# Stacking the single-field chunk's high and low parts, with a new order of pair kinds, in a recommender kernel

### What is the reference?

```python
e = jnp.stack([tbl_f[ids[:, f]] for f in range(39)], axis=1)   # (1024, 39, 16)
x0 = xk = e
for idx, (W, b) in enumerate(((w0, b0), (w1, b1), (w2, b2))):  # w0 (39, 39, 128); w1, w2 (39, 64, 128)
    z = relu(jnp.einsum('bhd,bkd,hks->bsd', x0, xk, W) + b[None, :, None])
    if idx != 2:
        xk = z[:, :64, :]
        direct.append(z[:, 64:, :])
    else:
        direct.append(z)
z = jnp.sum(jnp.concatenate(direct, axis=1), axis=-1)          # (1024, 256)
h = jnp.concatenate([z, dense_ctx], axis=1)
h = relu(h @ W_top1 + b_top1)
h = relu(h @ W_top2 + b_top2)
y = h @ W_top3
```

### Which lines change?

Field 3 gets a chunk of its own (pair 1, second chunk), with its rows in both partition halves and the same weights in both; before, the single field was in the last chunk. In that chunk the lower half keeps the high part and VectorE overwrites the upper half with the low part, so that two matmuls, by w_high and by w_low, replace three; both run in the low step, and the high tile is held until then. VectorE's subtraction for this pair becomes two instructions of 512 columns, the second on 64 partitions. The kinds of the pairs and the places of the gathers are new: layer 1 has 4 W, 4 P and 2 D (before 3, 4 and 3), layer 2 has 2 W, 5 P and 3 D as before, in another order. The copies of x0 that precede the spread are made by four DMAs a tile in place of two.

```diff
--- before.py
+++ after.py
@@ -28,13 +28,16 @@
 QUAD = 4
 QUADS = CHUNKS // QUAD
 QUAD_RING = 5
+STACKED = 1
+FIRST_QUAD = QUAD * 2 - 1
+TURNED_STEP = FIELDS - 1
 GATHER = 128
 GATHERS = OWN_ROWS * SAMPLES // GATHER
 GATHERED_RING = 4
 AHEAD = 3
 
-KINDS = {1: "PDPDPDPWWW", 2: "WPDPWPDPDP"}
-GATHERS_BEHIND = {1: {6: 7}, 2: {1: 1, 3: 1, 5: 1}}
+KINDS = {1: "WDPDPWPWPW", 2: "WDPDPWPDPP"}
+GATHERS_BEHIND = {1: {4: 1, 6: 1, 8: 5}, 2: {2: 1, 4: 1, 6: 1}}
 LAG = 3
 VECTOR_LAG = 2
 ALL = [(la, j) for la in (1, 2) for j in range(PAIRS)]
@@ -46,6 +49,12 @@
 BATCH_MAX = max(b - a for a, b in BATCHES) * SAMPLES
 HALVES = HID1 // 256
 DENSE_PARTS = HID1 // 128
+
+
+def field_of(quad, half, i):
+    if quad == 0:
+        return i if half == 0 else FIRST_QUAD - 1 - i
+    return FIRST_QUAD + 2 * QUAD * (quad - 1) + QUAD * half + i
 
 
 def of_kind(la, kinds):
@@ -258,9 +267,13 @@
 
                 half = COPIES // 2
                 for a in range(2):
-                    start = rows_of(k, QUAD * a, SCRATCH_ROWS)
-                    quads = bass.AP(start.tensor, start.offset, [[0, half], [2 * QUAD * COLS, QUADS], [1, QUAD * COLS]])
-                    sp.dma_start(x0c[k, :, half * a:half * (a + 1), :].rearrange("q n c -> n q c"), quads).then_inc(s_copied[k % 4], 16)
+                    mine = x0c[k, :, half * a:half * (a + 1), :]
+                    start = rows_of(k, field_of(0, a, 0), SCRATCH_ROWS)
+                    quad = bass.AP(start.tensor, start.offset, [[0, half], [COLS if a == 0 else TURNED_STEP * COLS, QUAD], [1, COLS]])
+                    sp.dma_start(mine[0].rearrange("n (r c) -> n r c", r=QUAD), quad).then_inc(s_copied[k % 4], 16)
+                    start = rows_of(k, field_of(1, a, 0), SCRATCH_ROWS)
+                    quads = bass.AP(start.tensor, start.offset, [[0, half], [2 * QUAD * COLS, QUADS - 1], [1, QUAD * COLS]])
+                    sp.dma_start(mine[1:].rearrange("q n c -> n q c"), quads).then_inc(s_copied[k % 4], 16)
 
             def spread(k, q):
 
@@ -270,7 +283,7 @@
                 if tile >= 0:
                     sp.wait_ge(s_prod[2], PAIRS * tile + 2 * quad + 2)
                 if q == 0:
-                    sp.wait_ge(s_copied[k % 4], 2 * 16 * (k // 4 + 1))
+                    sp.wait_ge(s_copied[k % 4], 4 * 16 * (k // 4 + 1))
                 copies = x0c[k, q, :, :].unsqueeze(1)
                 r = (QUADS * k + q) % QUAD_RING
                 sp.dma_start(x0_rows[:, r, :, :].rearrange("p c s -> p (c s)"),
@@ -392,7 +405,7 @@
                 else:
                     pe.wait_ge(s_high[la], high_done(k, la, j))
                     i = of_kind(la, "PD").index(j)
-                    for n in range(2):
+                    for n in range(1 if j == STACKED else 2):
                         moving = high_of(k, la, j)[:, n, :]
                         nc.tensor.matmul(z, w_high[la][:, 2 * i + n, :], moving, start=(j == 0 and n == 0), stop=False)
                         last = nc.tensor.matmul(z, w_low[la][:, 2 * i + n, :], moving, start=False, stop=False)
@@ -407,8 +420,13 @@
                 pe.wait_ge(*low_done(k, la, j))
                 i = of_kind(la, "PD").index(j)
                 for n in range(2):
-                    last = nc.tensor.matmul(z, w_high[la][:, 2 * i + n, :], low_of(k, la, j)[:, n, :],
-                                            start=False, stop=(ends and n == 1))
+                    if n == 1 and j == STACKED:
+                        both = high_of(k, la, j)[:, 1, :]
+                        nc.tensor.matmul(z, w_high[la][:, 2 * i + 1, :], both, start=False, stop=False)
+                        last = nc.tensor.matmul(z, w_low[la][:, 2 * i + 1, :], both, start=False, stop=ends)
+                    else:
+                        last = nc.tensor.matmul(z, w_high[la][:, 2 * i + n, :], low_of(k, la, j)[:, n, :],
+                                                start=False, stop=(ends and n == 1))
                 last.then_inc(s_mm[la], 1)
 
             def columns_of(b):
@@ -531,8 +549,15 @@
                 before = user_before(SPLIT, LOW_RING, k, (la, j))
                 if before:
                     dve.wait_ge(s_mm[before[1]], step_done(before[0], before[1], "low", before[2]))
-                nc.vector.tensor_tensor(low_of(k, la, j), product_of(k, la, j), high_of(k, la, j).bitcast(f32),
-                                        ALU.subtract).then_inc(s_low_vector[la], 1)
+                if j == STACKED:
+                    nc.vector.tensor_tensor(low_of(k, la, j)[:, 0, :], product_of(k, la, j)[:, 0, :],
+                                            high_of(k, la, j)[:, 0, :].bitcast(f32), ALU.subtract)
+                    upper = high_of(k, la, j)[HALF:SIZE, 1, :]
+                    nc.vector.tensor_tensor(upper, product_of(k, la, j)[HALF:SIZE, 1, :], upper.bitcast(f32),
+                                            ALU.subtract).then_inc(s_low_vector[la], 1)
+                else:
+                    nc.vector.tensor_tensor(low_of(k, la, j), product_of(k, la, j), high_of(k, la, j).bitcast(f32),
+                                            ALU.subtract).then_inc(s_low_vector[la], 1)
 
             def pair_products(k):
 
@@ -622,7 +647,10 @@
                 act.wait_ge(s_prod[la], PAIRS * k + j + 1)
                 before = user_before(SPLIT, HIGH_RING, k, (la, j))
                 if before:
-                    act.wait_ge(s_mm[before[1]], step_done(before[0], before[1], "first", before[2]))
+                    if before[2] == STACKED:
+                        act.wait_ge(s_mm[before[1]], step_done(before[0], before[1], "low", before[2]))
+                    else:
+                        act.wait_ge(s_mm[before[1]], step_done(before[0], before[1], "first", before[2]))
                     act.wait_ge(*low_done(*before))
                 nc.scalar.activation(high_of(k, la, j), product_of(k, la, j), ACT.Copy).then_inc(s_high[la], 1)
 
@@ -734,8 +762,8 @@
 
 def chunks_of(w, la):
 
-    full = np.concatenate([w, np.zeros((2 * CHUNKS - FIELDS, HALF, SIZE), w.dtype)])
-    full = full.reshape(QUADS, 2, QUAD, HALF, SIZE).transpose(1, 3, 0, 2, 4).reshape(128, PAIRS, 2 * SIZE)
+    fields = np.array([[[field_of(q, half, i) for half in range(2)] for i in range(QUAD)] for q in range(QUADS)])
+    full = w[fields.reshape(CHUNKS, 2)].transpose(1, 2, 0, 3).reshape(128, PAIRS, 2 * SIZE)
     return [full[:, of_kind(la, kinds), :].reshape(128, -1) for kinds in ("PD", "W")]
 
 
```

### What does the profiler show before the change?

How to read it: one execution, slowest core, us unless ns; L and a number is a source line. 1 busy time by engine, 2 the same in 40 slices (tenths; PEclk the granted TensorE clock), 3 DMA queues, 4 the chain that set the end, 5 groups by cost and what they waited for, 6 DMA issues and landing times.

```text
span 1264.3 us, 12570 instructions
## 1 busy us (share of the span) xinstructions
PE 1213.5 (96%) x4164; PEld 777.7 (62%) x4164; DVE 1123.1 (89%) x974; ACT 679.7 (54%) x782; POOL 994.8 (79%) x612
## 2 busy tenths in 40 slices
PE   3899999999999999999999999999999999999997
PEld 1466666666656666666666666666665666666665
DVE  2589999999988999999997999999998899999973
ACT  2365555556644556555555555555654456655543
POOL 6688888888876988888886888888886698885552
PEclk9899999999999999999999999999999999999998
DMA  7977766676665775776666576667665577677310
GB/s 224 341 290 287 263 230 236 249 285 240 230 224 176 279 279 200 271 273 238 231 232 237 215 259 229 239 250 284 241 231 218 178 282 264 220 267 266 116 59 1
DMA packets 82322, 295.03 MB, mean 233 GB/s; under 512 B 11583, under 2 KB 21567, under 8 KB 56528
## 3 DMA queue, kind: packets, MB, share of 16 engines
q1 hardware_dynamic: 72016, 291.58, 61.9%
q0 software_dynamic: 10240, 2.64, 2.2%
HBM read 291.55 MB, written 52.24 MB: 272 GB/s over the span
## 4 chain that ended last, share of the span: by engine, by line
PE 61%; DVE 21%; issue 7%; ACT 4%; DMA 3%; POOL 2%; DVEq 0%; SPq 0%; ACTq 0%; POOLq 0%
PE z_ps L390 22%; PE z_ps L373 14%; DVE kept L524 11%; PE z_ps L410 8%; PE z_ps L397 8%; PE z_ps L398 7%; DVE low L534 6%; DVE passing_ps L524 4%; ACT high L627 4%; DMA x_rows<-x0c 2%; POOL gathered L332 2%; PE spare_ps L440 1%; PE spare_ps L430 1%; PE spare_ps L431 1%; DMA x0t<-x0t 1%
## 5 line engine op out<-in xcount | busy, mean ns | idle before, releaser
L343 POOL TENSOR_TENSOR low<-kept,high 128x1024 fp32r<-128x1024 f32 x288 | 688.9, 2409 | 172.0 <-ACT high L627 138.1
L524 DVE TENSOR_TENSOR kept<-x_rows,z_ps 128x1024 f32<-128x1024 f32 x448 | 532.9, 1213 | 56.0 <-ACT z_ps L630 53.0
L397 PE MATMUL z_ps<-high,w_high 128*128 128x512 f32 x960 | 406.1, 423 | 22.7 <-ACT high L627 21.5
L627 ACT ACTIVATE high<-kept 128x1024 fp32r<-128x1024 f32 x288 | 305.4, 1060 | 226.6 <-DVE kept L524 217.9
L398 PE MATMUL z_ps<-high,w_low 128*128 128x512 f32 x960 | 379.5, 395 | 0.0
L332 POOL DMA_INDIRECT gathered<-in_table,index_sb x320 | 305.7, 955 | 83.4 <-issue 67.7
L410 PE MATMUL z_ps<-low,w_high 128*128 128x512 f32 x960 | 349.4, 446 | 0.0
L390 PE MATMUL z_ps<-kept,w_whole 128*128 128x512 f32 x640 | 301.4, 593 | 2.8 <-DVE kept L524 2.8
L534 DVE TENSOR_TENSOR low<-passing_ps,high 128x1024 fp32r<-128x1024 f32 x192 | 234.3, 1220 | 27.9 <-ACT high L627 16.5
L397 PEld LDWEIGHTS z_ps<-high,w_high 128*128 128x128 f32 x960 | 181.6, 189 | 112.4 <-ACT high L627 57.1
L410 PEld LDWEIGHTS z_ps<-low,w_high 128*128 128x128 f32 x960 | 181.0, 189 | 90.9 <-issue 61.2
(11 more groups left out here) (24 smaller groups left out, 167.6 us busy)
## 6 DMA issues: line engine op xcount, KB each, us to landing
x_rows<-x0c SPq DMA_DIRECT2D x160, 1024.0 KB, 5.2
right_sb<-x0t SPq DMA_DIRECT2D x31, 1792.0 KB
x0c<-x0t SPq DMA_DIRECT2D x64, 640.0 KB, 9.3
left_sb<-x0t SPq DMA_DIRECT2D x96, 80.0 KB
x0t<-x0t SPq DMA_DIRECT2D x32, 234.0 KB, 3.0
gathered<-in_table,index_sb POOLq DMA_INDIRECT x320
x0t<-gathered SPq DMA_DIRECT2D x32, 80.0 KB, 2.9
kept<-in_w_split SPq DMA_DIRECT2D x1, 1024.0 KB, 9.9
```

The source lines that it names most:

```text
L343: nc.gpsimd.tensor_tensor(low_of(k, la, j), product_of(k, la, j), high_of(k, la, j).bitcast(f32), ALU.subtract).then_inc(s_low_gpsimd[la], 1)
L397: nc.tensor.matmul(z, w_high[la][:, 2 * i + n, :], moving, start=(j == 0 and n == 0), stop=False)
L524: nc.vector.tensor_tensor(product_of(k, la, j), rows, xk, ALU.mult).then_inc(s_prod[la], 1)
L627: nc.scalar.activation(high_of(k, la, j), product_of(k, la, j), ACT.Copy).then_inc(s_high[la], 1)
```

### How fast was the old version?

| | |
|---|---|
| time, median of 3 runs | 1267.77 us (1267.07 to 1268.83) |
| profiled execution | 1266.16 us, span 1264.3 us |
| granted TensorE clock, mean | 0.992 |
| TensorE matmul busy | 1213.5 us, 96%, 4164 instructions |
| VectorE busy | 1123.1 us, 89%, 974 |
| GpSimd busy | 994.8 us, 79%, 612 |
| ScalarE busy | 679.7 us, 54%, 782 |
| chain that ended last | PE 61%, DVE 21%, issue 7%, ACT 4%, DMA 3%, POOL 2% |

### What happened to the run time?

The edit hardly moved the run time (+0.22%).

The changed kernel takes 1269.35 us (median of 20 runs, 1267.31 to 1272.26) against 1266.92 us for the kernel before (20 runs): ratio 1.0022, interval 1.0015 to 1.0029. It is slower by 0.2%; the forecast was 24 us faster. The profiled execution took 1268.82 us, span 1267.0 us.

A forecast was written before the change was run, and what follows sets the result against it. TensorE was taken to set the pace, VectorE close behind, with about 1.0 us of waiting in each 36.24 us tile. A period near 35.5 us saves 0.75 us x 32 = 24 us: 1244 us, range 1230 to 1264.

The forecast's parts named there:

- The gain of an ordinary tile: Whole tile: period falls from 36.24 us to near 35.5 us with 0.3 to 0.4 us of waiting left, 0.75 us gained.
- the price of subtracting the stacked pair in halves: VectorE, stacked pairs: the two subtractions, now in halves, cost back an estimated 0.1 to 0.2 us a tile.
- VectorE's total against TensorE's: Work in one tile: VectorE falls from 35.1 to about 34.1 us, below TensorE's 35.1 us.
- The D pair that layer 1 lost: Layer 1: one D pair fewer frees VectorE of one subtraction of 1.22 us.
- TensorE alone gains nearly nothing: TensorE's matmuls in a tile: two more unsplit chunks add 1.72 us, eight fewer matmuls save 1.83 us, gaining 0.1 us.
- The other side: End of layer 2: TensorE waits one whole GpSimd subtraction a tile, time near 1310 us; chance of slower 0.09.

### Why was the prediction wrong?

**The main cause of the outcome.** The step that failed first: the prediction worked out one ordinary tile and multiplied its gain by 32, as if all tiles were alike. In three of the 32 tiles the top MLP of a batch runs inside layer 2, and there the new order costs 3.7 to 4.9 us a tile, 12.6 us together, which is more than the 9.6 us that the other tiles won. The old order of kinds in layer 2 had a W pair (unsplit, plain fp32) at pair 4, counted from 0, just where ScalarE stops for the MLP's first relu and layer 0's relus; a W pair needs no rounding, so TensorE worked on while ScalarE was away. The change puts a P pair there, which ScalarE has to round first. Its product is ready at 364.3 us, but its rounding stands in ScalarE's queue behind those relus and starts at 370.25; TensorE is idle for 3.88 us, and then falls to the lower of its two clock levels for a while (granted clock 0.66 over the next 5.1 us, 0.51 in the middle 2.9 us of them). Two runs show that this is the cause. With only that rounding moved ahead of the relus, in those tiles alone, they fell from 50.3 to 51.5 us to 44.7 and the kernel took 1250.61 us, 1.4% less than the kernel before. With a W pair put back at pair 4 instead they took 46.0 us and the kernel 1254.24 us. Without the stacked chunk but with the new order they still took 51 to 52 us with the same gap of 3.89 us, so the stacking (the single-field chunk's high and low parts in two partition halves, two matmuls in place of three) is not what makes them long.

The result is about 26 us from the forecast. Some 15 us of that stand in the three MLP tiles, 12.6 us lost where 2.3 were to be won, and some 9 us in the 26 ordinary ones, which won 0.39 us each in place of 0.75.

That ScalarE keeps to the order of its queue, though the operand of a later instruction has been ready for six microseconds, is what the trace shows (product at 364.28, rounding at 370.25). The Trainium skill, PSUM — Partial Sum Buffer, section Engine vs sequencer instructions, says that the queues of ScalarE, VectorE and GpSimd are strict FIFO. The trace agrees. The lower clock shows in matmul pairs 0.43 us apart ahead of the gap and 0.85 us behind it. The Trainium skill, TensorE: Matmul & The Clock Gate, section What's actually happening, has the clock gated to 1.2 or 2.4 GHz by how busy TensorE has been recently. The trace agrees, in that the clock fell behind the idle stretch. The stop itself is 4.05 us and the lower clock 1.76 us of the 5.8 us that the moved rounding gave back in such a tile.

**The gain of an ordinary tile: right in sign, twice too large.** Forecast 0.75 us, measured 0.39 us (36.27 to 35.88). The term that was mis-sized is the price of subtracting the stacked pair in halves.
- It was set at 0.1 to 0.2 us a tile, without a row to work it out from. It is 0.50 us: VectorE's work in a tile is 34.02 us with the halves and 33.52 us without them. One subtraction of 1,024 columns takes a step of 1.13 us to the next instruction, the two halves of 512 take 0.69 and 0.73 us, 1.42 us together, twice a tile, which makes 0.58 us by steps. The second works on 64 partitions in place of 128 and is no shorter for it (694 and 684 ns). The Trainium skill, VectorE: DVE Perf Modes, section The TRN2 errata, gives an fp32 tensor_tensor add of N columns (N + 151)/0.96 ns, so a part that does not shrink with the columns. By it the estimate is 691 ns for 512 columns and 1224 ns for 1,024, and the trace's 684 to 694 and 1217 ns agree within about 1%. The step of 1.42 us is longer still than the two durations, 1.38 us, while a whole subtraction's step of 1.13 us is shorter than its duration.
- The forecast set VectorE's total against TensorE's (34.1 against 35.1 us) and let the larger one lead. In the changed kernel neither total is the pace. In a tile of the middle VectorE works 22.2 us without a pause, from layer 2's first product to layer 1's pair 4; ScalarE's rounding of it brings the loop to TensorE after 1.15 us; TensorE works 11.1 us to the end of layer 1; and behind 1.4 us for ScalarE's relus VectorE starts again: 35.87 us. Both pairs of halves lie in the first part. With 0.15 us in place of 0.58 us for them this loop would give about 35.4 us, an estimate from these times, close to the 35.5 us of the forecast.
- VectorE's 34.1 us itself came out (34.02 us), but by luck: 35.1 us, the busy time of the whole execution divided by 32, is more than the 34.72 us of an ordinary tile, and that error made up for the price of the halves. The D pair that layer 1 lost freed VectorE of 1.2 us, as forecast.

**TensorE alone gains nearly nothing, 0.1 us a tile: no run measured this by itself, and the stacking is worth less than nothing in this order.** Without the stacking, TensorE has 0.46 us more matmuls a tile and is busy 35.67 of 35.67 us, yet the tile is 0.2 us shorter than with it. The ordinary tile's whole gain, 36.27 to 35.67 us, comes from what the change does beside the stacking: the new kinds and their order, with the moved gathers and the new copies. No run separates these. The stacking takes 0.2 us of the gain back.

**The other side, as the prediction named it, did not happen.** It had two subtractions of 2.41 us in a row on GpSimd at the end of layer 2 hold TensorE up. In the changed kernel TensorE waits little for GpSimd's low parts: its weight loads stand 4.5 us for them in 19 waits of at most 0.2 us, over 800 us of the trace. The other half of that sentence, the stacked tile holding its place longer, is real in another order: with stacking and nearly the old kinds the ordinary tile took 37.90 us, and in layer 1 TensorE stood 1.16 us for the rounding that waited for that place, since the next user of the place was the next pair in TensorE's queue.

Open is how much of that 37.90 us comes from the exchange of two pairs in layer 2 that the run needed, and why the two halves lose the overlap that a whole subtraction has with the next instruction. Half the columns alone do not explain it: the MLP's VectorE add of 512 columns lasts 0.70 us and the next instruction starts 0.61 us after it (366.58 to 367.19). What the program does otherwise in the halves is that the second one begins at partition 64, not 0; no run tries that by itself.

### What carries over to other kernels?

An average over tiles hides the few that do something more: before a gain is multiplied by the number of tiles, read the periods one by one and step through the odd tiles, too. In a kernel whose engines work through fixed queues, the place of an operation in an order can be what hides another engine's stop, and after a new order each in-order queue has to be read again at its longest stop. A saving on one engine that is paid for on another counts only by what it does to the loop of engines that sets the period.

### What did the hardware show beyond that?

A stop of 3.88 us was followed by a stretch at the 1.2 GHz level (granted clock 0.51 over 2.9 us), and the work behind the stop took 1.76 us more than without it, almost half of the stop again. And a VectorE subtraction on half the partitions took as long as one on all of them (694 and 684 ns for 512 columns). Two such halves in a row also took longer from start to start, 1.42 us, than their durations together, while whole instructions on the same partitions overlapped by 0.09 us.
